# Splitting the second pair of routed rows ahead of the last shared block's gating, and moving that block's addition behind the third pair

### What does this kernel compute?

```python
probs = jax.nn.softmax(xt @ w_router, axis=-1)
top_w, top_i = jax.lax.top_k(probs, TOP_K)
top_w = top_w / jnp.sum(top_w, axis=-1, keepdims=True)
...
g = jax.nn.silu(jnp.einsum('td,edh->teh', xt, we1)) * jnp.einsum('td,edh->teh', xt, we3)
g = g * cw[:, :, None]
moe_out = jnp.einsum('teh,ehd->td', g, we2)
shared = jax.nn.silu(xt @ ws1) * (xt @ ws3) @ ws2
out = shared / (k + 1) + moe_out * (k / (k + 1))
...
x = x + gb * _L0_ffn_ref(h, ...)
```

### What was edited?

On ScalarE the high part of pair 1 now comes ahead of the silu of pair 0. On VectorE the low part of pair 1 follows that of pair 0 directly; the gated product of the third shared block comes behind both, and the block's addition to the residual comes behind the low part of pair 2, ahead of the product of pair 1. The amount of work is the same on every engine. The other two shared blocks are gated and added as before, one right behind the other.

```diff
             x_hi(0)
+            x_hi(1)
             for n in range(NPAIR + 2):
                 if n < NPAIR:
                     silu_rows(n)
-                if n == 0:
-                    x_hi(1)
                 if n + 2 < NPAIR:
                     x_hi(n + 2)
...
-            def shared_out(b):
+            def shared_gated(b):
...
+            def shared_added(b):
+
                 dve.wait_ge(s_gated, 2 * (b + 1))
                 mine = x1[:, b * BT:(b + 1) * BT, :]
                 done(dve, "z2", max(AT[b * BT:(b + 1) * BT]))
...
                 if n > SH and n % SH == 1:
-                    shared_out(n // SH - 1)
+                    shared_gated(n // SH - 1)
+                    shared_added(n // SH - 1)
...
             x_lo_rows(0)
-            shared_out(UNITS_FIRST // SH - 1)
+            x_lo_rows(1)
+            shared_gated(UNITS_FIRST // SH - 1)
             for n in range(NPAIR + 1):
                 if n in ADDED_AHEAD:
                     add_place(ADDED_AHEAD[n], 1)
                 if n < NPAIR:
                     g_rows(n)
-                if n == 0:
-                    x_lo_rows(1)
                 if n + 2 < NPAIR:
                     x_lo_rows(n + 2)
+                if n == 0:
+                    shared_added(UNITS_FIRST // SH - 1)
                 if 0 <= n - 1:
                     g_rows_lo(n - 1)
```

### Where does the old version spend its time?

How to read it: one execution, slowest core, us unless ns; L and a number is a source line. 1 busy time by engine, 2 the same in 40 slices (tenths; PEclk the granted TensorE clock), 3 DMA queues, 4 the chain that set the end, 5 groups by cost and what they waited for, 6 DMA issues and landing times.

```text
span 380.7 us, 7758 instructions
## 1 busy us (share of the span) xinstructions
PE 333.3 (88%) x2252; PEld 297.6 (78%) x2252; DVE 255.2 (67%) x806; ACT 190.3 (50%) x440; POOL 200.8 (53%) x285
## 2 busy tenths in 40 slices
PE   8989999999999999868889897788778877887995
PEld 5778898888899898736778796777667767877784
DVE  1889998999887756219986744543454345448797
ACT  2667777767865665414234444443444355346300
POOL 2687754357867655746740064555455545545820
PEclk9999999999999999969999999999999999999999
DMA  8236600002213996322232466556445544788824
GB/s 271 75 104 205 209 17 27 16 31 87 85 65 118 316 312 214 119 85 78 104 117 76 121 209 183 155 171 194 149 124 171 164 133 136 264 302 327 261 86 165
DMA packets 42280, 57.55 MB, mean 151 GB/s; under 512 B 5144, under 2 KB 34592, under 8 KB 42240
## 3 DMA queue, kind: packets, MB, share of 16 engines
q1 hardware_dynamic: 34288, 35.42, 30.7%
q0 software_dynamic: 6864, 19.80, 13.5%
q10 hardware_dynamic: 1088, 1.84, 1.5%
HBM read 32.64 MB, written 24.40 MB: 150 GB/s over the span
## 4 chain that ended last, share of the span: by engine, by line
PE 43%; DVE 27%; issue 13%; another core or an unknown queue 7%; ACT 7%; DMA 1%; POOL 1%; DVEq 0%; ACTq 0%
PE ps L1816 10%; PE ps L1818 10%; PE ps L1817 9%; PE ps L1990 4%; DVE y_in L1497 3%; DVE r_g L1771 2%; DVE gT_lo L1759 2%; ACT r_silu L1083 2%; DVE negmax L1626 2%; PE ps L2191 2%; PE ps L2092 1%; PE ps L1823 1%; DMA wmod_sb<-in_L_wmod_dram 1%; DVE bn L1197 1%
## 5 line engine op out<-in xcount | busy, mean ns | idle before, releaser
L817 POOL DMA_INDIRECT y_rows<-y_sb,aside x72 | 70.5, 980 | 87.9 <-ACT y_sb L1092 71.7
L776 POOL DMA_INDIRECT xg_rows<-hrow,slot_u x64 | 65.6, 1024 | 27.8 <-issue 20.0
L1816 PE MATMUL ps<-rpool 128*128 128x256 f32 (+3 forms) x152 | 49.8, 328 | 2.7 <-DVE rpool L1221 1.1
L1768 DVE TENSOR_TENSOR aside<-ends,aside 128x2 int32<-128x2 int32 (+1 forms) x40 | 6.3, 157 | 62.9 <-ACT r_silu L1083 55.4
L1816 PE MATMUL ps<-w_hi_routed,xT_hi 128*128 x158 | 45.2, 286 | 1.8 <-DVE xT_lo L1752 1.8
L1083 ACT ACTIVATE r_silu<-ps 128x256 f32<-128x256 f32 x40 | 15.8, 395 | 61.4 <-PE ps L1818 51.4
L1818 PE MATMUL ps<-rpool 128*128 128x256 f32 (+3 forms) x152 | 46.0, 302 | 0.0
L1817 PE MATMUL ps<-rpool 128*128 128x256 f32 (+3 forms) x152 | 45.9, 302 | 0.0
L1818 PE MATMUL ps<-w_hi_routed,xT_lo 128*128 x158 | 44.7, 283 | 0.0
L1817 PE MATMUL ps<-w_lo_routed,xT_hi 128*128 x158 | 44.6, 283 | 0.0
L1816 PE MATMUL ps<-w_hi_routed,gT_hi 128*128 x79 | 25.8, 326 | 15.1 <-DVE gT_lo L1759 15.0
(11 more groups left out here) (236 smaller groups left out, 928.8 us busy)
## 6 DMA issues: line engine op xcount, KB each, us to landing
xs<-xg_rows SPq DMA_DIRECT2D x68, 144.0 KB
y_in<-y_rows SPq DMA_DIRECT2D x16, 512.0 KB
xg_rows<-empty SPq DMA_DIRECT2D x4, 576.0 KB, 3.8
x_in<-in_L_attn_x_dram SPq DMA_DIRECT2D x16, 128.0 KB, 2.1
w_raw_routed<-in_L_ffn_we_dram SPq DMA_DIRECT2D x8, 256.0 KB
out_dram<-x SPq DMA_DIRECT2D x14, 128.0 KB, 1.8
xs_own<-xg_rows SPq DMA_DIRECT2D x11, 144.0 KB
wmod_sb<-in_L_wmod_dram ACTq DMA_DIRECT2D x3, 512.0 KB, 6.6
```

Of the source, the lines that this page charges most:

```text
L776: nc.gpsimd.indirect_dma_start(out=xg, out_offset=bass.IndirectOffsetOnAxis(ap=slot_u[:, t, k:k + 1].bitcast(U32), axis=0), in_=hrow[:, t, ...
L817: nc.gpsimd.indirect_dma_start(out=yb, out_offset=bass.IndirectOffsetOnAxis(ap=dest[:, 2 * n + i:2 * n + i + 1].bitcast(U32), axis=0), in_ ...
L1816: nc.tensor.matmul(dst, w[0], x_[0], start=first, stop=False)
```

### What were the times without the change?

| | |
|---|---|
| time before, median of 3 | 340.21 us |
| span of the profiled execution | 380.7 us (its time without the profile's records is not on record; the three runs took 339.83 to 340.35) |
| busy share PE / DVE / ACT / POOL | 88% / 67% / 50% / 53% |
| chain that ended last | PE 43%, DVE 27%, issue 13% |
| granted TensorE clock, mean | 0.990 |

### What happened to the run time?

About level: a run takes 0.47% less time than it did.

The change made the kernel faster: 338.55 us (median of 20 runs, 337.08 to 340.29) against 340.31 us before (20 runs). The ratio is 0.9953 with a 95% interval of 0.9940 to 0.9966, that is 1.2 to 2.0 us saved.

A forecast was written before the change was run, and what follows sets the result against it. The prediction took VectorE's order to bound the kernel where the change acts. About 1.9 us won by pair 2, less some 0.9 us wait at the first down product, left 1.0 to 1.1 us: 339.2 us, range 338.3 to 340.5.

The forecast's parts named there:

- VectorE's order: Where the change acts, VectorE's order bounds the kernel, with 1.28 us gated product and 1.23 us addition before pair 1's low part.
- The wait ahead of pair 1 goes whole: Between pair 0 and pair 1, TensorE's idle 1.65 us goes whole and pair 1 starts near 211.6 instead of 213.38.
- pair 2 starts 1.9 us earlier: At pair 2's start on TensorE: near 213.6 instead of 215.48, about 1.9 us won.
- Part of it is lost again at the first down product: The addition makes TensorE wait some 0.9 us; first down product near 216.5 instead of 217.57, about 1.0 to 1.1 us left.
- The loop and the end carry the gain on: From there pairs follow in 2.81 us, set by TensorE; the whole loop and additions behind it move forward by what is left.
- The rival outcome: In later pairs, VectorE stays behind TensorE; two waits near 0.9 us each give about 341.0 us; chance of slower 0.13.

### Why was the prediction right in its direction, and where its steps missed?

The forecast was 339.2 us (338.3 to 340.5), a kernel faster by 1.0 to 1.1 us; measured were 338.55 us and a gain of 1.76 us, with bounds of 1.2 to 2.0 us.

**The main cause.** Before the change both halves of pair 1's split stood, in program order, behind work on pair 0 that could not start until TensorE had ended pair 0's gate and up products: on ScalarE the high part behind the silu of pair 0, on VectorE the low part behind the product that reads this silu. TensorE therefore stood idle for 1.66 us between pair 0 and pair 1. With both halves in front, that wait is gone: counted from the start of pair 0's products, pair 1 starts at 1.88 instead of 3.78 us. Of the 1.90 us, 1.25 us are left at the start of pair 3, and the later stretches keep them. The trace of the kernel before shows the order at work: pair 1's rows had been turned by 198.25 us (197.65 and 0.60), yet ScalarE stood idle until the silu of pair 0 at 200.17, 1.92 us more, and took pair 1's high part only at about 200.5. The Trainium skill ("PSUM — Partial Sum Buffer", section "Engine vs sequencer instructions") says that the queues of ScalarE, VectorE and GpSimd are strictly first in, first out. By that rule ready work behind a waiting instruction waits too, and this trace agrees, with these 1.92 us.

**What bounds the kernel there: this step missed in part.** The prediction named VectorE's order, and counted 1.28 us of gated product and 1.23 us of addition as what stands ahead of pair 1. That work of the shared block hardly held pair 1 up. With nothing but the addition moved away from there, pair 1 still started at 3.71 us, VectorE idled 1.09 us behind the gated product until the silu came, and the kernel took 340.38 us against 340.24 us (ratio 1.0012, 0.9992 to 1.0032). In the old order VectorE's shared work, all but some 0.07 us of it, filled a wait that was there anyway. The product behind it, which needed the silu, was the hold. The prediction listed that product too, but gave it no weight. Its sum did not hang on this, as it took the wait as going whole once both halves are moved. No run moved one half alone. By the rows of the kernel before, the low part of pair 1 started at 201.40, behind the product (200.75 and 0.60), while the high part had ended at about 201.05 (200.45 and 0.60 for one copy); an estimate from these rows is that VectorE's half alone is worth at most some 0.35 us and ScalarE's half alone nothing, so that most of the gain takes both.

**The wait ahead of pair 1 goes whole, and pair 2 starts 1.9 us earlier: right.** Pair 1 starts 1.90 us earlier, pair 2 1.92 us.

**Part of it is lost again at the first down product: right in kind, mis-sized.** The addition, now ahead of the product of pair 1, was to cost TensorE some 0.9 us there and leave 1.0 to 1.1 us. It cost 0.66 us, of which TensorE's row shows 0.42 us as a wait, and 1.26 us are left. The estimate added VectorE's durations end to end, but in the profile neighbouring instructions overlap: the addition starts at 201.81 while the low part of pair 2 runs until 201.89, and the product of pair 1 starts at 202.94 while the addition runs until 203.03. So the low part of the gated rows ended 6.57 us after pair 0's start instead of the 6.8 us reckoned. That this addition is the cause of the loss was shown by putting it behind that low part: the first down product then started at 6.05 instead of 6.71 us.

**Both parts of the change work.** Pair 3 starts 8.77 us behind pair 0 before the change and 7.52 us after it. With pair 1's rows early but the shared block left in one piece it starts at 7.98 us, and the kernel took 339.50 us against 340.24 us. The addition behind pair 2's low part gives the other 0.46 us at pair 3, once the rows are early; moved by itself it gives 0.08 us there.

**The loop and the end carry the gain on: right.** From pair 3 to the turn of pair 36 the loop takes 98.15 us before and 98.03 us after, from there to the end 33.03 and 33.04 us; after the change TensorE has no wait between 206 and 300 us. The rival outcome, that VectorE would stay behind TensorE for more pairs, did not come about.

**What is left over.** The traces account for 1.25 us in the handover and 0.12 us in the loop, inside the bounds of 1.2 to 2.0 us. The remaining 0.34 us between the two traces arose ahead of the first instruction that the change touches. The start of pair 0 lay between 197.77 and 199.59 us over the profiled executions of seven kernels with the same order up to there, so this part lies within the spread between executions and is not shown to be an effect of the change. So 1.37 of the measured 1.76 us are traced to the change, and the rest is not.

**The place of the addition has two sides.** Behind the low part of pair 0's gated rows it gets out of TensorE's way by another 0.66 us, but the kernel took 339.73 us against 340.24 us, not told apart from the kernel before (ratio 0.9997, 0.9978 to 1.0016). A load on SyncE's queue waits for the addition, the load of pair 6's rows behind it was issued 9.11 us after the start of pair 0 instead of 6.19 us, and TensorE waited 1.61 us for these rows. With the waiting load moved behind pair 6's, that wait vanished and the kernel took 338.45 us against 340.07 us, as fast as with the change alone within the noise.

### What carries over to other kernels?

Where a pipeline starts, look in each engine's program order for an instruction of the next item that stands behind one which waits for the current item's product; ready work moved ahead of it fills the gap, here for 0.8 of the 1.25 us won. Work that fills an engine's wait is not the cause of the wait: see what ended the engine's idle time once the work is gone before putting its duration into the sum. And before an instruction is put off, list everyone who waits for its semaphore, transfers on a queue included: here pair 6's load, behind the load that waited, was put off too, and TensorE waited 1.61 us.

### What did the runs show of the hardware that was not expected?

With the addition put off, the loads of pair 6 and its successors were issued from 207.80 us on, and TensorE could turn pair 6's rows at 211.55, some 3.7 us later; that is more than the 2.83 us that the loop takes for one pair (204.82 to 207.65 between the first two down products after the change). Neighbouring instructions of VectorE overlapped by 0.08 to 0.09 us in the rows shown above. From the start of the addition (201.81) to the end of the low part of pair 0's gated rows (204.26 and 0.42) the six rows of VectorE add up to 3.33 us and took 2.87 us.
